# Denser placement of the Q/K/V blocks, and the combine's product moved from VectorE to GpSimd

## The edit

The Q/K/V blocks of the next pass are placed among the items from item 30 on at every 14th item, two at every 28th, so that they are all placed by item 170 of 280; before, one stood at every 15th item unless a group of rows had just been finished, and what was left stood ahead of the pass's last item. In the combine, GpSimd waits for its loads of `g` and `s` and multiplies them itself; VectorE only adds `x`.

```diff
-            cool = 0
             for idx2, it in enumerate(base):
-                if idx2 == len(base) - 1:
-                    while qi < len(qk):
+                merged.append(it)
+                if qi < len(qk) and idx2 >= 30 and (idx2 - 30) % 14 == 0:
+                    merged.append(qk[qi])
+                    qi += 1
+                    if qi < len(qk) and (idx2 - 30) % 28 == 0:
                         merged.append(qk[qi])
                         qi += 1
-                merged.append(it)
-                if it["kind"] == "C2":
-                    if it["t"] == 4 * it["j"] + 3:
-                        cool = 2
-                    elif cool > 0:
-                        cool -= 1
-                if (qi < len(qk) and idx2 >= 30 and (idx2 - 30) % 15 == 0
-                        and cool == 0):
-                    merged.append(qk[qi])
-                    qi += 1
...
         e.wait_ge(sem["dCX0" if sl == 0 else "dCX1"], 16 * (k2 // 2 + 1))
-        e.wait_ge(sem["dCG0" if sl == 0 else "dCG1"], 16 * (k2 // 2 + 1))
-        e.wait_ge(sem["dCS0" if sl == 0 else "dCS1"], 16 * (k2 // 2 + 1))
+        e.wait_ge(sem["gCM"], k2 + 1)
...
-        e.tensor_tensor(s.xnb[:, sl * 1024:sl * 1024 + 1024],
-                        s.KT[:, sl * 1024:sl * 1024 + 1024],
-                        s.QT[:, sl * 1024:sl * 1024 + 1024],
-                        ALU.mult)
-        e.drain()
         e.tensor_tensor(vauo[:, sl * 1024:sl * 1024 + 1024],
                         s.xnb[:, sl * 1024:sl * 1024 + 1024],
                         xb[sl], ALU.add).then_inc(sem["vCM"], 1)
...
# gpsimd_cmb_q, after the two loads of tile b have been issued:
+            e.wait_ge(sem["dCG0" if sl == 0 else "dCG1"], 16 * (k2 // 2 + 1))
+            e.wait_ge(sem["dCS0" if sl == 0 else "dCS1"], 16 * (k2 // 2 + 1))
+            e.tensor_tensor(s.xnb[:, sl * 1024:sl * 1024 + 1024],
+                            s.KT[:, sl * 1024:sl * 1024 + 1024],
+                            s.QT[:, sl * 1024:sl * 1024 + 1024],
+                            ALU.mult)
+            e.drain().then_inc(sem["gCM"], 1)
```

More of the change, by code:

```diff
@@ L304, in alloc @@
             "tC1", "aC1", "vC1",
-            "tC2", "aC2", "gC2", "tU2", "vC2", "vC1r", "vM", "aRS",
+            "tC2", "aC2", "gC2", "tU2", "vC2", "vC1r", "vM", "aRS", "gCM",
             "vCM",
@@ L568, in gpsimd_cmb_q @@
             i = NT - 1 - k2
+            sl = k2 % 2
             if k2 == 0:
@@ L574, in gpsimd_cmb_q @@
             e.wait_ge(sem["dS30" if spar == 0 else "dS31"], scount)
-            e.dma_start(s.QT[:, (k2 % 2) * 1024:(k2 % 2) * 1024 + 1024],
-                        gr[:, i, :]).then_inc(sem["dCG0" if k2 % 2 == 0
+            e.dma_start(s.QT[:, sl * 1024:sl * 1024 + 1024],
+                        gr[:, i, :]).then_inc(sem["dCG0" if sl == 0
                                               else "dCG1"], 16)
-            e.dma_start(s.KT[:, (k2 % 2) * 1024:(k2 % 2) * 1024 + 1024],
-                        sr[:, i, :]).then_inc(sem["dCS0" if k2 % 2 == 0
+            e.dma_start(s.KT[:, sl * 1024:sl * 1024 + 1024],
+                        sr[:, i, :]).then_inc(sem["dCS0" if sl == 0
                                               else "dCS1"], 16)
+            e.wait_ge(sem["dCG0" if sl == 0 else "dCG1"], 16 * (k2 // 2 + 1))
[5 more added lines that the diff above has]
+            e.drain().then_inc(sem["gCM"], 1)
     def tensor_prog(self, e):
```

## The program it belongs to

```python
xn = _layernorm(x, axis=-1)
# s: attention, HEADS = 16, HEAD_DIM = 64, N = 4096
Q = (xn @ Wq).reshape(b, n, HEADS, HEAD_DIM)
K = (xn @ Wk).reshape(b, n, HEADS, HEAD_DIM)
V = (xn @ Wv).reshape(b, n, HEADS, HEAD_DIM)
scores = jnp.einsum('bqhd,bkhd->bhqk', Q, K) / math.sqrt(HEAD_DIM)
alpha = jax.nn.softmax(scores, axis=-1)
alpha = jnp.where(causal, alpha, 0)      # after the softmax
s = jnp.einsum('bhqk,bkhd->bqhd', alpha, V).reshape(b, n, d)
...
g = _silu(_L0_ffn_ref(xn, ...))          # routed experts, causal attention
x = x + s * g
```

## The kernel as it stood

| | |
|---|---|
| time, median of 3 (lowest to highest) | 3534.46 us (3529.67 to 3539.32) |
| profiled execution: time, span of the slowest core | 3533.71 us, 3531.9 us |
| busy: PE, DVE, ACT, POOL | 72%, 64%, 60%, 7% of the span |
| 2880 to 3200 us: PE, DVE, ACT, POOL busy | 246.01, 222.40, 260.14, 28.75 us of 320 |
| 3200 to 3530 us: PE, DVE, ACT, POOL busy | 158.75, 206.10, 186.92, 53.19 us of 330 |

### One profiled run, no edit

The page is one execution under the profiler, slowest core; times in us unless marked ns, Lnnn a source line. Parts: engine busy times, 40 slices in busy tenths (PEclk is TensorE's granted clock), DMA queues, the critical chain, the costliest instruction groups (busy, mean ns, idle before and its releaser), DMA issues.

```text
span 3531.9 us, 59878 instructions; the slowest of 8 cores (3517.5 to 3531.9 us)
## 1 busy us (share of the span) xinstructions
PE 2559.6 (72%) x18642; PEld 1154.9 (33%) x18642; DVE 2273.1 (64%) x5890; ACT 2117.1 (60%) x2466; POOL 256.9 (7%) x706
## 2 busy tenths in 40 slices
PE   2179997674677778778777777877777787775551
PEld 2034444332233333333333333333333333332220
DVE  7447774232367666676776767677666766776765
ACT  0000004411178877877887888788778788886752
POOL 0100000000000000010000001000000100011012
PEclk9999999898877777777777777777777777775655
DMA  5410000113100000000000000000000000003346
GB/s 156 141 38 1 1 1 1 57 54 128 60 3 4 4 6 4 4 7 3 4 4 6 4 4 7 3 4 4 6 4 4 7 3 4 4 6 112 109 146 207
DMA packets 35776, 117.11 MB, mean 33 GB/s; under 512 B 5778, under 2 KB 5778, under 8 KB 35474
## 3 DMA queue, kind: packets, MB, share of 16 engines
q1 hardware_dynamic: 22738, 71.34, 6.0%
q0 software_dynamic: 12736, 41.95, 4.0%
HBM read 79.72 MB, written 33.55 MB: 32 GB/s over the span
## 4 chain that ended last, share of the span: by engine, by line
PE 32%; ACT 22%; DVE 18%; issue 16%; DMA 8%; DVEq 4%; POOL 1%; ACTq 0%; SPq 0%; POOLq 0%
ACT stagef L1365 6%; PE PB L895 6%; ACT expC L1350 6%; PE PB L880 5%; PE PB L909 5%; DVE cacc L1089 4%; PE PB L809 4%; ACT stagef L1350 4%; PE PB L812 3%; PE PB L767 3%; PE PB L824 3%; ACT R L1365 3%; DVE tmpc L1213 2%; DMA KTt<-s_sp 2%; DVE stagef L1089 2%
## 5 line engine op out<-in xcount | busy, mean ns | idle before, releaser
L1213 DVE TENSOR_REDUCE tmpc<-stagef 128x2 f32<-128x1024 bf16 (+2 forms) x726 | 811.8, 1127 | 253.2 <-ACT stagef L1365 196.1
L1350 ACT ACTIVATE expC<-PB 128x1024 bf16<-128x1024 f32 x768 | 846.5, 1102 | 101.0 <-PE PB L895 101.0
L1365 ACT ACTIVATE stagef<-PB 128x1024 bf16<-128x1024 f32 x600 | 660.7, 1101 | 218.1 <-PE PB L909 142.1
L1213 DVE TENSOR_REDUCE tmpc<-R 128x2 f32<-128x1024 bf16 (+2 forms) x362 | 406.2, 1122 | 124.6 <-ACT R L1365 95.7
L1350 ACT ACTIVATE stagef<-PB 128x1024 bf16<-128x1024 f32 x384 | 425.5, 1108 | 80.5 <-PE PB L895 80.5
L895 PE MATMUL PB<-R 64*128 64x512 bf16 x1152 | 292.6, 496 | 235.9 <-ACT stagef L1365 140.0
L895 PE MATMUL PB<-QTt,KTt 64*128 64x512 bf16 x1152 | 283.0, 480 | 142.7 <-ACT stagef L1365 77.7
L1365 ACT ACTIVATE R<-PB 128x1024 bf16<-128x1024 f32 x296 | 326.0, 1101 | 82.6 <-PE PB L909 61.1
L689 PE MATMUL PB<-R,xnT 128*128 128x512 bf16 x1536 | 338.9, 381 | 1.0 <-DVE lnat L1006 0.9
L1330 ACT ACTIVATE expC<-PB 128x512 bf16<-128x512 f32 x144 | 74.1, 611 | 362.5 <-PE PB L733 362.3
L909 PE MATMUL PB<-R 64*128 64x512 bf16 (+3 forms) x1088 | 256.3, 463 | 42.5 <-ACT expC L1350 18.3
(11 more groups left out here) (162 smaller groups left out, 2882.8 us busy)
## 6 DMA issues: line engine op xcount, KB each, us to landing
stagef<-x SPq DMA_DIRECT2D x64, 512.0 KB, 4.2
out<-Vau SPq DMA_DIRECT2D x32, 512.0 KB, 3.6
g_sp<-stagef SPq DMA_DIRECT2D x32, 256.0 KB, 2.0
s_sp<-s_stage POOLq DMA_DIRECT2D x64, 128.0 KB, 2.4
QTt<-g_sp POOLq DMA_DIRECT2D x32, 256.0 KB, 5.7
KTt<-s_sp POOLq DMA_DIRECT2D x32, 256.0 KB, 5.8
R<-qp POOLq DMA_DIRECT2D x8, 512.0 KB, 5.5
R<-kp POOLq DMA_DIRECT2D x8, 512.0 KB, 4.9
```

Of the source, the lines that this page charges most:

```text
L1213: e.tensor_reduce(s.tmpc[:].rearrange("p (h c) -> p h c", h=2)[:, :, c:c + 1], s.c1scr((m1 - 1) % 3)[:, 0:2 * kw] .rearrange("p (h k) -> p ...
L1350: e.activation(s.expCs(es), PB[[0, 1, 3][it["slot"]]][:, :], AF.Exp).then_inc(sem["aC2"], 1)
L1365: e.activation(scr[:, 0:1024], pbsrc[:, 0:1024], AF.Exp).then_inc(sem["aC1"], 1)
```

## Measured

Slower: a run takes 2.1% more time than it did.

The changed kernel takes 3607.65 us (median of 10 runs; before, 3538.34 us over 10 runs on the same chips). The ratio is 1.0211, 95% interval 1.0161 to 1.0262: slower, by 69 us between the medians and by 74 us on core 3 of the profiled executions; that it is by more than 2% is not certain. In the profiled execution of the changed kernel cores 4 to 7 had a lower granted clock than the others (0.772 to 0.776 against 0.784 to 0.788), so every stage in this document is read on core 3, which ran undisturbed.

What follows compares the result with a forecast made beforehand. It took the passes as bound by the TensorE-ScalarE-VectorE chain, the last pass by VectorE's waits for the combine's loads. 3534 + 30 (passes) + 75 (last pass) = about 3639 us; predicted 3635, 3570 to 3700 in 8 of 10 cases.

Steps and rivals of the forecast that it cites:

- The combine: Last pass: GpSimd's loads and products make it slower, +75 us: +104 us of waiting less some 30 given back.
- the part on the Q/K/V blocks: Main-stage passes: placing Q/K/V blocks earlier, some in pairs, was put at +30 us.
- No load runs ahead: Last pass: GpSimd waits for each pair of loads and multiplies before issuing the next; 8 to 9 us a tile.
- the extra wait: Last pass: VectorE covers about 4 of 8 to 9 us a tile; +13 us for four tiles, +104 in eight groups.
- the repayment: Last pass: products spared on VectorE (at most 22 us) and less crowded loads take some 30 us back.
- masks would queue behind the combine: Last pass: the next group's masks also queue behind the combine on GpSimd; no size given.
- The passes: Seven passes: 35 pairs, each about 1.1 us above two single blocks, about +39 us; less perhaps 1 us a pass, +30.
- The price of a block: Main-stage passes: ScalarE idles 3.19 us at a V block, 3.07 at a Q/K block; some 1.6 of each hidden.
- The rival named beforehand: Whole kernel: blocks shorten by about 10 us a pass, last pass loses only 20; about 3490 us; faster given 8%.

## Review

### Why the prediction was right, and which step of it failed

The forecast was 3635 us, slower; measured were 3607.65 us, 69 us slower by the medians. The combine (the last pass's `x + s * g`) was forecast right in its direction and cause; the part on the Q/K/V blocks had the wrong sign.

**The main cause is the combine.** With the combine changed alone the kernel took 3634.58 us, 96 us more than before; with the blocks moved alone 3516.2 us, 23 us less. GpSimd now issues a tile's loads, waits for them, multiplies and signals before it issues the next. That chain is 7.75 us a tile, where VectorE has only 2.4 us of work between two tiles, and VectorE's wait in the last pass rose from 92.9 to 198.8 us. The other engines follow it on two ways: ScalarE waits for VectorE to free its buffers, and TensorE waits for ScalarE 45.6 us more than before; and the causal masks, which GpSimd makes behind the combine in the same queue, keep TensorE waiting 32.2 us more. The last pass grew by 80.7 us, and the last group's combine behind it by 10.9.

**No load runs ahead: right, but only half of the chain.** With loads issued one tile ahead and the product still on GpSimd the kernel took 3548.09 us: about 60 us come back. With the loads one at a time and the product back on VectorE it took 3539.9 us: about 68 us come back. Neither the lost run-ahead nor the slow product accounts for the whole; the two in one in-order chain do, and breaking it at either place recovers most. What is left in both goes mostly with TensorE's wait for masks (38.1 and 40.4 us, against 16.8 with the blocks moved alone).

**Its sizes: the extra wait right in part by luck, the repayment too large.** The forecast took the product at about 2 us (measured 2.11), and the extra wait at 13 us for four tiles, 104 us in eight groups; measured were 105.9. But it took 8 to 9 us a tile, of which VectorE would cover about 4; measured were 7.75 and 2.4, two misses that pull opposite ways. And its terms do not give the 13: 8.5 less 4 is 18 us for four tiles, where VectorE already waited 12 (97.5 us in eight groups), so they give 6. It then took back 30 us for the spared products and for loads that land sooner. The loads did land sooner, in 2.9 and 4.0 us instead of 5.7 and 5.8, but that is already in the 7.75 us. What came off was 22.1 us of products, while VectorE's waits for ScalarE ahead of its sums grew by 8 (30.3 to 38.4 us): 14 us in all, and 105.9 less 14 is the 92 us that the combine cost on core 3, against the 75 forecast. That masks would queue behind the combine was right, but the sum had no term for it.

**The passes: the step that failed.** The forecast said that two blocks back to back hide 1.6 us once instead of twice, so that a pair costs 1.1 us more, +30 us in seven passes. Instead six passes became 19.4 us shorter. Over them a pair cost ScalarE 6.8 us of idleness, 3.39 a block, against 3.44 for a single block before. The price of a block was taken as a constant from two samples, while for single blocks before it ran from 2.15 to 5.59 us. The second block of a pair ran at a granted clock of 1.00 throughout in all 30 pairs: 1.9 us for a V block and 3.6 for a Q/K block, where the means before were 2.9 and 4.5. That is about 1 us less, near the 1.1 us that a pair was to lose; that the one pays for the other is argued, not shown by a run.

**What stays open.** The gain does not need the pairs: with single blocks at every 14th item the kernel took 3510.02 us, and a pass 306.5 us against 306.6 with pairs. Nor is it enough to clear the end of the pass: with single blocks spaced by 15 and nothing at the end it took 3554.51 us, and a pass 311.7 us against 309.8 before. The passes go with the mean time of a V block's matmul (530 ns before, 471 after, 475 with single blocks at 14, 543 with single blocks at 15), and with how many of 48 V blocks ran wholly at a granted clock of 1.00 (8, 24, 20 and 6). Why those places meet the full clock more often was not isolated, and that the clock of the V blocks causes the gain is not shown.

The two errors partly cancel: the combine cost about 17 us more than forecast on core 3, and the blocks ended near -20 instead of +30.

The rival named beforehand, 3490 us, supposed that denser Q/K/V work holds TensorE's clock higher, by 10 us a pass, and that the combine loses only 20 us because loads issued one by one land sooner. One half was right in its direction: more V blocks ran at the full clock, though a pass gained 3.2 us rather than 10. The other half, a combine that costs only 20 us, did not come.

### What to carry to other kernels

Moving a product to an engine that is mostly idle can cost more than it saves when that engine also feeds the loads: one in-order queue that issues, waits and computes turns latencies that used to overlap into a sum, here 7.75 us a tile against 2.4 us of work at its consumer. Before moving work, write down that sum per tile and compare it with the consumer's pace, and list what else the same queue makes: here TensorE waited 32 us more for masks behind the combine, in a pass that grew by 81. Issuing the next tile's loads ahead of the wait gave back about 60 of the 92 us. Look at the spread of a block's price, and at the granted clock in it, before arguing about a microsecond of overlap: here single blocks cost from 2.15 to 5.59 us.

### What the hardware showed

Here a product on GpSimd took longer beside an add on VectorE that reads two tensors from SBUF. With loads ahead (timeline, core 3), the last product of a group starts within such an add:

```profile
3316.16 1.23 DVE L542 TENSOR_TENSOR Vau<-R,stagef 128x1024 f32<-128x1024 bf16 x1 [4.49 <-POOLq L579]
3316.30 3.06 POOL L575 TENSOR_TENSOR R<-KTt,QTt 128x1024 bf16<-128x1024 bf16 x1 [3.32 <-DMA KTt<-s_sp]
```

It takes 3.06 us; 8 of that kernel's 32 products took 3.06 to 3.15 us, and the other 24 took 2.11 to 2.13. A product beside a sum of VectorE, which reads one tensor, stayed at 2.13. The adds themselves kept their 1225 ns. The Trainium skill, "SBUF — State Buffer", section "🔬 SBUF: two separate sides", says that VectorE and GpSimd share one pair of ports under an exclusive lock, taken for a whole instruction, which an operation of VectorE with two SBUF inputs also needs. By that rule the product, which started later, stands until the add ends: 1.09 us, near the 0.95 measured. It goes the other way round too: in the same kernel four 128 x 1 additions of VectorE that began at 3181.21 us, 0.29 us ahead of a product of 2.13, took 2.66 us together, where six of them took 0.51 us elsewhere (before, at 3337.42).

The product of 128 x 1024 bf16 took 2110 ns on GpSimd and 690 on VectorE, a factor of 3.1. The Trainium skill, "GPSIMD Engine Reference", section "3.1 Elementwise — side-by-side cycle accounting", gives a factor of 1.96 for an f32 add; no run here has that shape, and for this bf16 product the measurement decides.

TensorE's granted clock switches within a block. The Q/K block that starts at 1615.83 us after the change (windows of core 3: PE, PEld, DVE, ACT, POOL busy, then the granted clock) meets 0.50 ahead of it and in its first 1.2 us and 1.00 after that, and a block that stands second in a pair runs at 1.00 throughout (the third line; so it is in all 30 pairs of the six passes):

```profile
1611.00:1617.00 6.00, 5.64 (x39) 2.40 (x38) 4.42 (x12) 6.00 (x8) 0.00 (x0) 0.50 0.01 1
1617.20:1619.90 2.70, 2.70 (x14) 1.12 (x12) 1.59 (x5) 0.30 (x1) 0.00 (x0) 1.00 0.00 0
1635.90:1639.50 3.60, 3.60 (x20) 1.51 (x17) 0.62 (x4) 0.00 (x0) 0.00 (x0) 1.00 0.00 0
```

These are its two levels, 1.2 and 2.4 GHz. Ahead of the rise TensorE was busy with the short matmuls of the items and then with the block's first few, 5.64 of those 6 us. Over the whole of the six passes the mean was 0.77 before and 0.76 after, so the mean does not tell which blocks meet which level.
